# Loading the next x chunk and making its moments in the middle of a step, in a normalised graph layer

## The chip, the cores and the metric

The kernel runs on one core of one Trainium2 chip. The metric is the device time of a run in microseconds. All inputs and the output are fp32 and lie in HBM.

## What is computed

Sizes: x is 4096 x 256, adj is 4096 x 4096, W is 256 x 256, b has 256 elements.

```python
h = relu(layernorm(x))                      # over the 256 columns, eps 1e-5
rowsum = adj.sum(axis=1)
d = where(rowsum > 0, rowsum ** -0.5, 0)
out = relu((d[:, None] * adj * d[None, :]) @ h @ W + b)
return x + out
```

## The kernel before

**Tiling.** The contraction over the 4096 columns of adj runs in 8 steps (k = 0 to 7) of 512 columns, that is four tiles (j) of 128. The output rows are 8 panels (i) of 512. In step k the kernel goes over the 8 panels; the pair (k, i) has the running number g = 8k + i and one slot of adj transposed, `adj_t[g]`, 128 x 2048 fp32, 1 MiB. A panel in this text is one such pair: 24 matmuls of 512 columns (4 tiles, 2 halves of the 256 features, and 3 products: high part by high part, high by low, low by high, so that fp32r matmuls give nearly fp32 accuracy).

**What is made for a panel.** ACT rounds slot g from `at` to `hi` (`round_slot`, L186), DVE makes `lo = at - hi` (`subtract`, L273), and PE multiplies (L364 to L366). `hi` and `lo` are rings of 2, so slot g is rounded once panel g - 2 is done. `at` is a ring of 4: SP loads slot g once `subtract(g - 4)` is done. Panels i >= 2 go to one of two `moved` PSUM buffers and are added to `acc` by DVE (`gather`, L281 and L284); panels 0 and 1 stay in PSUM (`held`).

**What is made for a step.** Each tile j of 128 columns needs `G[j] = s[j] * relu(x - mean)`, in a high and a low part, with `s = d * rstd`:
- the row sums of adj: SP loads `nat`, half a row block of 1 MiB each, two for a tile (m = 2j, 2j + 1; ring of 4), and ACT sums each (`sum_nat`, L180). The nats of step k + 1 are spread over step k, one in each slot: in slot q of step k it is m = 8(k + 1) + q.
- the x chunk c = k of 4 tiles: SP loads it into `h[c % 2]` (`load_x`, L140 and L141, which waits until G of chunk c - 2, the former user of that buffer, is made: `G_ready >= 4(c - 1)`). DVE makes the statistics (`take_stats`, L258, four instructions), POOL the mean and rstd of the whole chunk (`moments`, L217 to L230, nine small instructions in a chain), and per tile POOL makes d and s (`scale_of`, L232), ACT centres (`centre`, L191, which waits for the moments of its chunk) and DVE makes G (`make_G`, L264 and L266).

**The order written out.** Every engine runs one list in order, and a wait holds everything behind it on that engine.
- SP: x chunk 0, the first eight nats, then for each step the x chunk of the next step, and for each q the slot g = 8k + q followed by the nat of that q.
- ACT: for each q `round_slot(g)`, `sum_nat`, and after an odd nat `centre`.
- POOL: for each step `moments(k)`, then `scale_of` for its four tiles.
- DVE: in step k, at q = 0 first `take_stats(k + 1)`; then for each q `gather(k, q)`, `subtract(g + 2)`, and at q = 1, 3 and 5 `make_G` of tiles 4k + 4, 4k + 5 and 4k + 6. At q = 7 the order is `gather(k, 7)`, `make_G(4k + 7)`, `subtract`. So the last G of a step is made only when the last panel of the step before it has been gathered.
- PE: panels in order; the first panel of a step waits for each tile's G, the others for `hi` and `lo` alone. In the last step each panel is also projected with W (L378).

Of the kernel before, what the change touches and what calls it, by code (L numbers as in the profile page):

```python
# [20 lines left out]
BW = PW // P  # L21
SW = 4
# [9 lines left out]
def build(nc, x, adj, adj_t, w, b, out):  # L32
# [5 lines left out]
    STEPS = NB // SW  # L38
# [12 lines left out]
    with ExitStack() as ctx:  # L51
# [73 lines left out]
        def nats_after(k, q):  # L125

            m = 2 * SW * (k + 1) + q * NATS
            return range(m, m + NATS) if k < LAST else range(0)

        def fresh_x(k):  # L130

            return k * SW // BW if k * SW % BW == 0 else None

        def slot_done(g):
            return SLOT_PANELS * (g + 1)

        @block.sync
        def _(sp):
            def load_x(c):
                at_least(sp, G_ready, BW * (c - 1))  # L140
                sp.dma_start(h[c % 2][:, :, :], x[c]).then_inc(x_landed[c % 2], DMA)  # L141

            def load_nat(m):
                at_least(sp, nat_summed, m - LN + 1)
                sp.dma_start(nat[m % LN][:, :], adj_rows[m // 2, m % 2]).then_inc(nat_landed[m % LN], DMA)

            def load_slot(g):
                at_least(sp, lo_ready, g - LA + 1)
                sp.dma_start(at[g % LA][:, :, :], adj_t[g]).then_inc(at_landed[g % LA], DMA)

            load_x(0)
            for m in range(2 * SW):
                load_nat(m)
            for k in range(STEPS):
                if k < LAST and fresh_x(k + 1) is not None:
                    load_x(fresh_x(k + 1))
                if k == LAST:
                    sp.dma_start(w_sb[:, :, :], w.rearrange("(f p) n -> p f n", p=P)).then_inc(w_landed, DMA)
                    sp.dma_start(b_sb[:, :], b.partition_broadcast(P)).then_inc(b_landed, DMA)
                for q in range(SLOTS):  # L160
                    load_slot(SLOTS * k + q)
                    for m in nats_after(k, q):
                        load_nat(m)
            sp.wait_ge(nat_summed, 2 * NB)
            for i in range(LN):
                sp.dma_start(x_out[i], x[i]).then_inc(x_out_landed[i], DMA)
            for i in range(NP):
                sp.wait_ge(out_ready, i + 1)
                sp.dma_start(out[i], x_out[i % LN]).then_inc(stored[i % LN], DMA)
                if i + LN < NP:  # L170
                    sp.wait_ge(stored[i % LN], DMA)
                    sp.dma_start(x_out[i % LN], x[i + LN]).then_inc(x_out_landed[i % LN], DMA)
            for e in range(LN):
                sp.wait_ge(stored[e], DMA * (NP // LN))
# [30 lines left out]
        @block.gpsimd  # L205
        def _(pool):
            step = [0]

            def then(ins):
                step[0] += 1  # L210
                ins.then_inc(pool_step, 1)
                pool.wait_ge(pool_step, step[0])

            then(nc.gpsimd.memset(minus_half[:, :], -0.5))

            def moments(c):
                tiles = slice(c * BW, (c + 1) * BW)  # L217
                pool.wait_ge(stats_made, BW * (c + 1))
                then(nc.gpsimd.tensor_tensor(out=mean2[:, :], in0=stats[:, :, 1], in1=stats[:, :, 4], op=ALU.add))
                nc.gpsimd.tensor_scalar(minus_mean[:, tiles], mean2[:, :], -0.5, None, ALU.mult)  # L220
                then(nc.gpsimd.tensor_tensor(out=mean_dif[:, :], in0=stats[:, :, 1], in1=stats[:, :, 4],
                                             op=ALU.subtract))
                nc.gpsimd.tensor_tensor(out=m2[:, :], in0=stats[:, :, 2], in1=stats[:, :, 5], op=ALU.add)
                then(nc.gpsimd.tensor_tensor(out=mean_dif2[:, :], in0=mean_dif[:, :], in1=mean_dif[:, :],
                                             op=ALU.mult))
                nc.gpsimd.tensor_scalar(m2_eps[:, :], m2[:, :], 1.0 / D, EPS, ALU.mult, ALU.add)
                then(nc.gpsimd.tensor_scalar(mean_dif2[:, :], mean_dif2[:, :], 0.25, None, ALU.mult))
                then(nc.gpsimd.tensor_tensor(out=var[:, :], in0=mean_dif2[:, :], in1=m2_eps[:, :], op=ALU.add))
                nc.gpsimd.tensor_tensor(out=rstd[:, tiles], in0=var[:, :], in1=minus_half[:, :],  # L229
                                        op=ALU.pow).then_inc(rstd_ready, 1)  # L230

            def scale_of(j):  # L232
                one = slice(j, j + 1)
                pool.wait_ge(nat_summed, 2 * (j + 1))
                then(nc.gpsimd.tensor_tensor(out=row_sum[:, one], in0=part[:, j, 0:1], in1=part[:, j, 1:2],  # L235
                                             op=ALU.add))
                nc.gpsimd.tensor_scalar(row_pos[:, one], row_sum[:, one], 0.0, None, ALU.is_gt)
                then(nc.gpsimd.tensor_scalar(row_safe[:, one], row_sum[:, one], TINY, None, ALU.max))
                then(nc.gpsimd.tensor_tensor(out=row_pow[:, one], in0=row_safe[:, one], in1=minus_half[:, 0:1],  # L239
                                             op=ALU.pow))  # L240
                then(nc.gpsimd.tensor_tensor(out=d[:, one], in0=row_pow[:, one], in1=row_pos[:, one], op=ALU.mult))
                pool.wait_ge(rstd_ready, j // BW + 1)
                nc.gpsimd.tensor_tensor(out=s[:, one], in0=d[:, one], in1=rstd[:, one],  # L243
                                        op=ALU.mult).then_inc(s_ready, 1)

            for k in range(STEPS):
                if fresh_x(k) is not None:
                    moments(fresh_x(k))
                for j in range(SW * k, SW * (k + 1)):
                    scale_of(j)  # L250

        @block.vector
        def _(dve):
            def take_stats(c):
                dve.wait_ge(x_landed[c % 2], DMA * (c // 2 + 1))
                at_least(dve, rstd_ready, c)
                for t in range(BW):
                    nc.vector.bn_stats(stats[:, t, :], h[c % 2][:, t, :]).then_inc(stats_made, 1)  # L258

            def make_G(j):  # L260
                own = h[j // BW % 2][:, j % BW, :]
                dve.wait_ge(h_ready, j + 1)
                dve.wait_ge(s_ready, j + 1)
                nc.vector.tensor_scalar(G[:, j, 0, :], own, s[:, j:j + 1], None, ALU.mult).then_inc(G_hi_made, 1)  # L264
                dve.wait_ge(G_hi_made, j + 1)
                nc.vector.scalar_tensor_tensor(out=G[:, j, 1, :], in0=own, scalar=s[:, j:j + 1],  # L266
                                               in1=G[:, j, 0, :].bitcast(F32), op0=ALU.mult,
                                               op1=ALU.subtract).then_inc(G_ready, 1)

            def subtract(g):  # L270
                dve.wait_ge(hi_ready, g + 1)
                at_least(dve, panel_done, slot_done(g - RING))
                nc.vector.tensor_tensor(out=lo[g % RING][:, :, :], in0=at[g % LA][:, :, :],  # L273
                                        in1=hi[g % RING][:, :, :].bitcast(F32),
                                        op=ALU.subtract).then_inc(lo_ready, 1)
# [31 lines left out]
            take_stats(0)  # L307
            for j in range(SW):
                make_G(j)
            subtract(0)  # L310
            subtract(1)
            for k in range(LAST):
                fresh = fresh_x(k + 1)
                for q in range(SLOTS):
                    g = SLOTS * k + q
                    if fresh is not None and q == 0:
                        take_stats(fresh)
                    for i in range(SLOT_PANELS * q, SLOT_PANELS * (q + 1)):
                        if i >= HELD:
                            gather(k, i)  # L320
                    if q == SLOTS - 1:
                        for m in nats_after(k, q):
                            if m % 2:
                                make_G(m // 2)
                    subtract(g + 2)
                    if q < SLOTS - 1:
                        for m in nats_after(k, q):
                            if m % 2:
                                make_G(m // 2)
# [87 lines left out]
```

## Time and profile before

| | us |
|---|---|
| median of three runs (lowest, highest) | 446.4 (445.77, 447.8) |
| the profiled execution | 447.77 |
| its span, first to last instruction | 446.0 |
| PE busy in it | 391.5 (88%) |
| DVE busy | 265.4 (60%) |
| ACT busy | 258.4 (58%) |
| POOL busy | 80.5 (18%) |
| mean granted TensorE clock | 0.971 |
| HBM traffic over the span | 330 GB/s |

Busy time is that of one profiled execution. Matmuls overlap in the records (each lasts 0.39 us and the next starts 0.23 us after it), so the busy share of PE doesn't say how near it is to its peak; the starts of matmuls do.

### The profile page before, as it was taken

The page shows a single profiled execution, that of the slowest core. Times are in us where ns is not written, and L with a number is a line of the kernel's source. Part 1 is how long each engine was busy: PE and PEld are TensorE (multiplying, and loading weights), DVE is VectorE, ACT ScalarE, POOL GpSimd, SP SyncE. Part 2 cuts the span into 40 slices and gives each one's busy share as a digit, 9 for nine tenths or more (in the row PEclk, how much of TensorE's full clock was granted, in tenths as well). Part 3 has the DMA queues.
Part 4 walks back from the last instruction along what each step waited for, and adds up shares of the span by engine and source line. Part 5 has one row for each costly group of instructions (what it writes and reads, how often), then busy time and mean ns, then how long its engine had stood idle before and what let it go on. Part 6 is the DMA issues. An engine that isn't in the chain of part 4 may idle for free.

```text
span 446.0 us, 4572 instructions
## 1 busy us (share of the span) xinstructions
PE 391.5 (88%) x1664; PEld 321.6 (72%) x1664; DVE 265.4 (60%) x250; ACT 258.4 (58%) x225; POOL 80.5 (18%) x269
## 2 busy tenths in 40 slices
PE   0019999979997999899997999799979999999995
PEld 0008788858885888678885888588868888888884
DVE  1133677557774467557754678356755777487745
ACT  4875877467767477567746776757756753221100
POOL 2323111321103111311122020311131110000000
PEclk9999999989997999989998999899998999999999
DMA  8999999999996899889996999699978655663222
GB/s 342 423 419 422 420 421 424 416 420 420 403 391 262 355 384 384 333 343 381 384 383 276 397 384 378 252 406 384 388 309 359 242 189 190 247 272 141 96 94 94
DMA packets 22325, 147.48 MB, mean 331 GB/s; under 512 B 2464, under 2 KB 2848, under 8 KB 5920
## 3 DMA queue, kind: packets, MB, share of 16 engines
q1 hardware_dynamic: 22304, 147.20, 82.7%
q8 instruction: 13, 0.21, 0.2%
q14 instruction: 8, 0.07, 0.0%
HBM read 143.00 MB, written 4.19 MB: 330 GB/s over the span
## 4 chain that ended last, share of the span: by engine, by line
PE 70%; ACT 7%; DVE 6%; DMA 6%; issue 5%; POOL 4%; SPq 0%; ACTq 0%
PE moved L364 21%; PE moved L365 20%; PE moved L366 20%; PE held L378 6%; ACT hi L186 6%; DVE lo L273 4%; DMA at<-in_adj_t 3%; DMA nat<-in_adj 3%; DVE stats L258 2%; POOL rstd L229 2%; ACT nat L180 1%; PE held L366 1%; PE held L365 1%; PE held L364 1%; POOL minus_mean L220 0%
## 5 line engine op out<-in xcount | busy, mean ns | idle before, releaser
L273 DVE TENSOR_TENSOR lo<-at,hi 128x2048 fp32r<-128x2048 f32 x64 | 146.7, 2292 | 83.1 <-ACT hi L186 83.1
L186 ACT CAST hi<-at 128x2048 fp32r<-128x2048 f32 x64 | 122.0, 1906 | 116.8 <-PE moved L366 107.7
L364 PE MATMUL moved<-hi,G 128*128 128x512 f32 x384 | 155.8, 406 | 17.0 <-DVE lo L273 17.0
L365 PE MATMUL moved<-lo,G 128*128 128x512 f32 x384 | 153.7, 400 | 0.0
L366 PE MATMUL moved<-hi,G 128*128 128x512 f32 x384 | 153.5, 400 | 0.0
L180 ACT ACTIVATE nat<-nat 128x2048 f32<-128x2048 f32 x64 | 122.3, 1912 | 8.1 <-DMA nat<-in_adj 7.8
L364 PEld LDWEIGHTS moved<-hi,G 128*128 128x128 f32 x384 | 74.7, 194 | 35.5 <-issue 19.8
L366 PEld LDWEIGHTS moved<-hi,G 128*128 128x128 f32 x384 | 74.7, 194 | 16.2
L365 PEld LDWEIGHTS moved<-lo,G 128*128 128x128 f32 x384 | 74.7, 195 | 15.8
L284 DVE TENSOR_TENSOR acc<-moved,acc 128x1024 f32<-128x1024 f32 x42 | 51.4, 1224 | 53.1 <-PE moved L366 53.1
L364 PE MATMUL held<-hi,G 128*128 128x512 f32 x128 | 51.0, 399 | 32.2 <-DVE lo L273 32.2
L364 PEld LDWEIGHTS held<-hi,G 128*128 128x128 f32 x128 | 24.7, 193 | 37.3 <-issue 32.2
L365 PE MATMUL held<-lo,G 128*128 128x512 f32 x128 | 50.7, 396 | 0.0
L366 PE MATMUL held<-hi,G 128*128 128x512 f32 x128 | 50.7, 396 | 0.0
L235 POOL TENSOR_TENSOR row_sum<-part 128x1 f32<-128x1 f32 x32 | 10.4, 326 | 190.8 <-ACT nat L180 190.8
L191 ACT ACTIVATE h<-h,minus_mean 128x256 f32<-128x256 f32 x32 | 16.0, 499 | 34.0 <-POOL rstd L229 34.0
L378 PE MATMUL held<-w_sb,acc 128*128 128x256 f32 x128 | 28.8, 379 | 0.0
L365 PEld LDWEIGHTS held<-lo,G 128*128 128x128 f32 x128 | 24.7, 193 | 5.2
L366 PEld LDWEIGHTS held<-hi,G 128*128 128x128 f32 x128 | 24.6, 192 | 5.2
L378 PEld LDWEIGHTS held<-w_sb,acc 128*128 128x128 f32 x128 | 24.3, 190 | 3.5
L264 DVE TENSOR_SCALAR G<-h,s 128x256 fp32r<-128x256 f32 x32 | 11.1, 348 | 20.1 <-POOL s L243 20.1
L239 POOL TENSOR_TENSOR row_pow<-row_safe,minus_half 128x1 f32<-128x1 f32 x32 | 18.2, 568 | 2.7
(26 smaller groups left out, 126.0 us busy)
## 6 DMA issues: line engine op xcount, KB each, us to landing
nat<-in_adj SPq DMA_DIRECT2D x64, 1024.0 KB, 8.4
at<-in_adj_t SPq DMA_DIRECT2D x64, 1024.0 KB, 6.1
h<-in_x SPq DMA_DIRECT2D x8, 512.0 KB, 9.8
nat<-in_x SPq DMA_DIRECT2D x8, 512.0 KB, 4.6
out<-nat SPq DMA_DIRECT2D x8, 512.0 KB, 2.6
w_sb<-in_w SPq DMA_DIRECT2D x1, 256.0 KB, 9.7
b_sb<-in_b SPq DMA_DIRECT2D x1, 128.0 KB, 9.6
```

What stands on the lines that cost most here:

```text
L180: nc.scalar.activation(nat[m % LN][:, :], nat[m % LN][:, :], ACT.Copy, accum_out=part[:, m // 2, m % 2:m % 2 + 1]).then_inc(nat_summed, 1)
L186: nc.scalar.copy(hi[g % RING][:, :, :], at[g % LA][:, :, :]).then_inc(hi_ready, 1)
L191: nc.scalar.activation(own, own, ACT.Relu, bias=minus_mean[:, j:j + 1]).then_inc(h_ready, 1)
L235: then(nc.gpsimd.tensor_tensor(out=row_sum[:, one], in0=part[:, j, 0:1], in1=part[:, j, 1:2], op=ALU.add))
L239: then(nc.gpsimd.tensor_tensor(out=row_pow[:, one], in0=row_safe[:, one], in1=minus_half[:, 0:1], op=ALU.pow))
L264: nc.vector.tensor_scalar(G[:, j, 0, :], own, s[:, j:j + 1], None, ALU.mult).then_inc(G_hi_made, 1)
L273: nc.vector.tensor_tensor(out=lo[g % RING][:, :, :], in0=at[g % LA][:, :, :], in1=hi[g % RING][:, :, :].bitcast(F32), op=ALU.subtract).the ...
L284: nc.vector.tensor_tensor(out=acc[:, i, :, :], in0=moved[n % ROT][:, :, :], in1=acc[:, i, :, :], op=ALU.add).then_inc(taken, 1)
L364: nc.tensor.matmul(into[:, f, :], big, hi[g % RING][:, t, :], start=begins, stop=False)
L365: nc.tensor.matmul(into[:, f, :], big, lo[g % RING][:, t, :], start=False, stop=False)
L366: mm = nc.tensor.matmul(into[:, f, :], small, hi[g % RING][:, t, :], start=False, stop=ends)
L378: mm = nc.tensor.matmul(held[i % HELD][:, a, t * D:(t + 1) * D], acc[:, i, f, tile * P:(tile + 1) * P], w_sb[:, f, :], start=(f == 0), sto ...
```

## The change

SP loads x chunk 1 right after the first eight nats (where it was before), and from then on the chunk of two steps on, `load_x(k + 2)`, in slot q = 1 of step k: behind slot 8k + 1 and ahead of the nat of q = 1. DVE makes its statistics at the start of q = 4 of step k, ahead of `gather(k, 4)`, and POOL its moments between the third and the fourth `scale_of` of step k + 1's tiles. In the prologue DVE makes the statistics of chunk 1 after G of tile 1, and POOL its moments after `scale_of(1)`. The wait inside `load_x` is as it was; for c = k + 2 it reads `G_ready >= 4(k + 1)`. No instruction is added or removed.

```diff
             load_x(0)
             for m in range(2 * SW):
                 load_nat(m)
+            load_x(1)
             for k in range(STEPS):
-                if k < LAST and fresh_x(k + 1) is not None:
-                    load_x(fresh_x(k + 1))
...
                 for q in range(SLOTS):
                     load_slot(SLOTS * k + q)
+                    if q == 1 and k + 2 < STEPS:
+                        load_x(k + 2)
                     for m in nats_after(k, q):
                         load_nat(m)
...
             for k in range(STEPS):
-                if fresh_x(k) is not None:
-                    moments(fresh_x(k))
+                if k == 0:
+                    moments(0)
                 for j in range(SW * k, SW * (k + 1)):
                     scale_of(j)
+                    if k == 0 and j == 1:
+                        moments(1)
+                    if j == SW * k + 2 and 1 <= k < LAST:
+                        moments(k + 1)
...
             take_stats(0)
             for j in range(SW):
                 make_G(j)
+                if j == 1:
+                    take_stats(1)
...
             for k in range(LAST):
-                fresh = fresh_x(k + 1)
                 for q in range(SLOTS):
                     g = SLOTS * k + q
-                    if fresh is not None and q == 0:
-                        take_stats(fresh)
+                    if q == 4 and k + 2 < STEPS:
+                        take_stats(k + 2)
```

## Rows read from the trace of the kernel before

**Rows 1.** Waits over the whole span: waiter, releaser, total us, times, longest us.
```profile
ACT h L191 <- POOL rstd L229: 34.0, 7, 5.0
PE moved L364 <- DVE lo L273: 17.0, 7, 2.8
```

**Rows 2.** Chain that ended last: start us, length us, what; restarts of PE.
```profile
46.36 0.47 PE moved L364
...
92.90 0.76 PE moved L364
...
136.43 1.90 ACT hi L186
138.36 2.30 DVE lo L273
140.80 0.76 PE moved L364
...
286.56 0.49 PE moved L364
...
334.70 0.77 PE moved L364
```

**Rows 3.** Timeline of PE: start us, length us, line; panel 16, and before the stall.
```profile
126.99 0.39 PE L364 MATMUL held<-hi,G 128*128 128x512 f32 x1
...
137.65 0.39 PE L366 MATMUL held<-hi,G 128*128 128x512 f32 x1
```

**Rows 4.** Timeline of DVE at the end of panel 15 (tile 11's G).
```profile
127.19 1.23 DVE L284 TENSOR_TENSOR acc<-moved,acc 128x1024 f32<-128x1024 f32 x1 [1.15 <-PE moved L366]
...
128.72 0.48 DVE L266 SCALAR_TENSOR_TENSOR G<-h,s,G 128x256 fp32r<-128x256 f32 x1
```

**Rows 5.** Timeline of SP's DMA issues: slots 17 and 18.
```profile
109.75 0.33 SPq L149 DMA_DIRECT2D at<-in_adj_t  x1
...
115.19 0.33 SPq L149 DMA_DIRECT2D at<-in_adj_t  x1
```

**Rows 6.** Timelines of SP, DVE and ACT at the start, when the queue is empty.
```profile
0.72 0.38 SPq L141 DMA_DIRECT2D h<-in_x  x1
...
4.11 1.40 DVE L258 BATCH_NORM_STATS2 stats<-h 128x6 f32<-128x256 f32 x4 [4.11 <-DMA h<-in_x]
...
6.69 1.91 ACT L180 ACTIVATE nat<-nat 128x2048 f32<-128x2048 f32 x1 [4.69 <-DMA nat<-in_adj]
...
9.18 1.91 ACT L180 ACTIVATE nat<-nat 128x2048 f32<-128x2048 f32 x1 [0.49 <-DMA nat<-in_adj]
```

**Rows 7.** Stretches: PE, PEld, DVE, ACT, POOL busy, clock, DMA share, GB/s.
```profile
46.40:81.30 34.90, 34.90 (x154) 28.93 (x155) 24.09 (x21) 25.63 (x23) 6.00 (x18) 1.00 1.01 420
...
140.80:147.00 6.20, 6.20 (x15) 4.85 (x16) 3.04 (x3) 3.52 (x4) 2.00 (x6) 0.51 0.83 320
```

**Rows 8.** Timelines of ACT, POOL, DVE and PE in the prologue.
```profile
27.87 1.90 ACT L186 CAST hi<-at 128x2048 fp32r<-128x2048 f32 x1 [1.36 <-DMA at<-in_adj_t]
...
26.19 0.19 POOL L235 TENSOR_TENSOR row_sum<-part 128x1 f32<-128x1 f32 x1 [3.01 <-ACT nat L180]
...
27.97 0.19 POOL L243 TENSOR_TENSOR s<-d,rstd 128x1 f32<-128x1 f32 x1
...
38.45 0.20 POOL L219 TENSOR_TENSOR mean<-stats 128x4 f32<-128x4 f32 x1 [10.30 <-DVE stats L258]
...
41.52 0.19 POOL L235 TENSOR_TENSOR row_sum<-part 128x1 f32<-128x1 f32 x1
...
28.65 0.48 DVE L266 SCALAR_TENSOR_TENSOR G<-h,s,G 128x256 fp32r<-128x256 f32 x1
...
32.19 0.76 PE L364 MATMUL held<-hi,G 128*128 128x512 f32 x1 [32.19 <-DVE lo L273]
...
45.51 0.39 PE L366 MATMUL held<-hi,G 128*128 128x512 f32 x1
```

**Rows 9.** Timeline of DVE in slot q = 5 of step 1 (tile 10's G).
```profile
118.31 2.29 DVE L273 TENSOR_TENSOR lo<-at,hi 128x2048 fp32r<-128x2048 f32 x1 [0.78 <-ACT hi L186]
...
121.75 1.22 DVE L284 TENSOR_TENSOR acc<-moved,acc 128x1024 f32<-128x1024 f32 x1 [0.36 <-PE moved L366]
```

More of the change, by code:

```diff
@@ L128, in nats_after @@
             return range(m, m + NATS) if k < LAST else range(0)
-        def fresh_x(k):
-            return k * SW // BW if k * SW % BW == 0 else None
         def slot_done(g):
```

## The prediction

> **What bounds the kernel now.** I read the waits first. PE waits seven times in the middle for `lo`, 17.0 us in all, the longest 2.8 us; ACT waits seven times for POOL's rstd, 34.0 us in all, 5.0 at the longest [rows 1]. The chain that ended last joins the two: the statistics of the next chunk are taken at the first slot of a step, POOL makes nine small instructions of them, ACT can't centre and so can't round the slot behind it until 136.43, DVE subtracts from 138.36, and PE restarts at 140.80 [rows 2]. Panel 16, the first of step 2, started at 126.99, and the last matmul of panel 17 at 137.65 [rows 3]. A panel at full clock is 5.44 us (SP issues one slot per panel, 115.19 - 109.75 [rows 5]), so PE would have gone on at 126.99 + 10.88 = 137.87, and the stall is 2.93 us start to start. Behind it the granted clock is 0.51, TensorE's lower level, 1.2 GHz, for some 6 us [rows 7]. Between restarts the trace has 46.54 us (46.36 to 92.90), then 47.90; from the first restart to the last it is 334.70 - 46.36 = 288.34 in six periods [rows 2]. The first of them shows no slow clock (1.00 to 81.3 [rows 7]), so six clean ones would be 279.2, and the slow clock cost 9.1 in five of them, 1.8 each. A stall is thus worth 2.9 + 1.8 = 4.7 us, at the six steps 1 to 6; in step 0 the like wait is mostly hidden behind the slow first panels. The rest is PE at its pace. DMA is no limit: 16.5 MiB per step (8 slots, 8 nats, half a MiB of x) at the 420 GB/s of a full queue [rows 7] take 2.50 us per MiB, 41.2 us, against 43.5 for eight panels.
>
> **The statistics and the moments.** Moved to q = 4 and between two `scale_of`, they leave the chain. DVE's four instructions, 1.40 us [rows 6], now lie ahead of `gather(k, 4)`. Between a subtract that starts at 118.31 and the next gather at 121.75 DVE has 0.36 us free in a slot with a G [rows 9], as q = 3 is, so the gather comes some 1.1 us late; the subtract behind it has over a microsecond before PE wants it (2.3 of subtract behind 1.1 + 1.2 in a panel of 5.44), so 0. POOL has a `scale_of` of 2.0 us every 10.9 us, and the moments' 3.1 us (38.45 to 41.52 [rows 8]) fit between: 0. If these covers failed, each would cost at most its own part, six times 1.1 us for DVE and six times 3.1 for POOL; I give them no share of the range, since the free time stands in the rows.
>
> **The load, and the queue behind it.** This is the step that decides. `load_x(k + 2)` overwrites the buffer of chunk k, so it waits for `G_ready >= 4(k + 1)`, the last G of step k itself. That G is made at the end of the DVE list of step k - 1, behind the gather of its last panel. For step 2 it is made by 128.72 + 0.48 = 129.20, the gather having started at 127.19 [rows 4]. SP comes to this wait long before: slot 17, ahead of it, is issued at 109.75, and slot 18, behind it, at 115.19 [rows 5]. So SP stands at the wait for some 19 us, and nat 25, slot 18 and all that follows stand behind it. Before, the x load with its older chunk never waited. The queue drains, and from 129.20 SP issues x, nat 25, slot 18, nat 26, slot 19 in one burst into an empty queue.
>
> What such a burst takes stands at the start of the trace, in the same order of sizes: x issued at 0.72 is used at 4.11, the MiB behind it at 6.69, the next at 9.18, so 3.39, 5.97 and 8.46 us after the first issue [rows 6]. Nat 25 lands at 129.2 + 6.0 = 135.2, its sum (2.0) and the centring (0.4) end at 137.6; slot 18 lands at 137.7. Both let ACT round slot 18 from 137.7 instead of 136.43. From there to PE it is 140.80 - 136.43 = 4.37 us [rows 2], so PE restarts at 142.06: the stall is 4.2 us instead of 2.9, **+1.26 us**. The wait for POOL is gone and a wait for DMA has taken its place, a little longer. The price of the restart has bounds on both sides: if slot and nat landed as soon as the first MiB alone (5.97), the stall would be set by the nat's sum, about the same 137.6, so at least +1.2 unless the nat too comes sooner; and if x and nat shared the queue evenly with the slot, the nat would come up to 2.5 us later, +3.7. I take +1.26, the row in the same order. After the burst DMA brings two MiB in 5.0 us, a panel takes 5.44, so slot 19 is in time by half a microsecond and later ones by more: no second stall.
>
> The Trainium skill, DMA: Bandwidth & Descriptors, Anatomy of one DMA, gives a transfer 2.0 us fixed plus its bytes at 436 GB/s, fitted on another issuing path; as an estimate that makes the 2.5 MiB of the burst 8.0 us, where the start of this trace has 8.46 [rows 6]. By the page the slot would be 0.5 us sooner and the five stalls together 2 us cheaper, but the sum goes by the row.
>
> This wait exists for k = 0 to 5; x chunk 8 isn't there. So it gives five stalls (steps 1 to 5): 5 x 1.26 = **+6.3 us**. At step 6 nothing waits any more, neither for POOL nor for SP: one stall of 2.9 and its slow clock of 1.7 go, **-4.6 us**.
>
> **The slow clock.** Five longer idle times (4.0 instead of 2.8 us) are each followed by slow matmuls. The rows before have 0 (first period), 1.4 (second), 1.8 on average. I take 1.9, **+0.5 us** for five. The bounds are 0 and about 3 each, that is -9 and +6 in all. The Trainium skill, TensorE: Matmul & The Clock Gate, Part 1, says that the chip watches activity in periods that run free of the program, so that the count of slow matmuls varies from run to run; the unequal costs here agree, and no term hangs on it.
>
> **The prologue.** `take_stats(1)` now stands on DVE between G of tile 1 and G of tile 2, and `moments(1)` on POOL ahead of `scale_of(2)`. Both wait for x chunk 1, which SP issues after the eight nats and ahead of slot 0. Slot 0 lands at 27.87 [rows 8], one MiB behind x, so x lands at 27.87 - 2.50 = 25.4. Then 1.4 of statistics (26.8), 3.1 of moments (29.9), two `scale_of` of 2.0 each (26.19 to 28.16 [rows 8]; 33.9), and 1.0 to the end of G of tile 3 (28.16 to 29.13 [rows 8]; 34.9). Before, that G was there at 29.13. The two subtracts are behind it on DVE, and 2.4 later PE starts: 37.3 instead of 32.19. The first two panels took 32.19 to 45.51 + 0.23, 13.55 us with their slow clock [rows 8], so panel 2 starts at 50.85. x chunk 2 waits for G of tile 3 as well (34.9), and slot 2 is at PE 8.46 + 4.37 later, 47.8: hidden. Panel 2 started at 46.36 before [rows 2], so **+4.5 us**. Bounds: 3.5 if the first panels see less of the slow clock, 5.5 if more.
>
> **Sum.** +4.5 + 6.3 + 0.5 - 4.6 = +6.7 us. On the profiled execution's own terms its span goes from 446.0 to 452.7 and its time from 447.8 to 454.5. That execution lies 1.4 us over the median of the three runs, 446.4, to which I add the same: **453.1 us**.
>
> **Rivals.**
> - *The stalls go, as the moved moments allow* (faster, 4%). Mechanism: SP doesn't stand long enough at the wait for slot 18 to be late. It decides at one point: the last G of a step would have to be there 4.2 us before 129.20. Then six stalls of 2.9 and their slow clock (9.1 + 1.7) go and the start stays: 446.4 - 17.6 - 10.8 + 4.5 = 422.5. Against it: that G stands behind the gather of panel 15, which PE ends at 127.2 [rows 4].
> - *The restart is no dearer than POOL's chain* (about the same, 8%). If the burst let ACT round 1.3 us sooner, the stall stays 2.9, and the sum is +4.5 - 4.6: 446.3. It needs nat 25 within 4.7 us of the first issue, where the start had 5.97 [rows 6].
> - *The longer idle time brings two slow stretches each* (slower still, 10%), as one period had about 2.9 (140.80 to 147.00 at 0.51 [rows 7]): 5 x 1.1 more, or the shared queue with up to 2.5 more a stall: 458 to 466.
> - The forecast: 78%, its own range 450 to 457.
>
> **How the numbers follow.** The range leaves out the faster case, most of the equal one and the far end of the slower: 449.5 to 458.5. A measurement of this kernel can tell about 0.5% from no change, 2.2 us; slower by more than that (over 448.6) takes the forecast and the slow rival, 88%; same 8%; faster 4%.
>
> **What would show it.** PE's first matmul at 37.3; restarts of PE behind `lo` at steps 1 to 5 alone, near 98.6 and then every 47.7 us plus the slow clock, each with 4.0 us idle before it; ACT's wait for POOL's rstd gone, and instead five waits of ACT for the nat of about 6 us; SP's x load right behind the last G of a step, with 15 us and more without an issue before it, and a hole in the DMA share at each step end up to the fifth; nothing at step 6. If SP's slot 18 is issued before the last G of its step, the prediction is wrong at its root; if PE restarts less than 12.5 us after that G, the burst was overpriced.

## The result and the profile after

The changed kernel takes 457.1 us (median of 4 runs, 456.25 to 457.13), against 447.1 for the kernel before (median of 4 runs on the same chip). The ratio is 1.022, 95% interval 1.020 to 1.024: slower, as forecast, and by 10 us where 6.7 were forecast. The 457.1 lie inside the range of 449.5 to 458.5, but 0.1 over the 457 at which the forecast's own range ends. The profiled execution took 456.25 us, its span 454.4; in the other three the span was 455.3.

The page of the profile after: busy time in tenths of 40 equal slices, the granted clock of PE, and the DMA rate.

```profile
PE   0007999959997999969996999969999999999995
...
PEclk9999999989999799979999899969999999999999
...
GB/s 345 425 337 341 425 420 340 169 423 423 420 92 400 422 424 278 216 427 423 419 65 417 419 423 246 297 426 423 418 423 420 413 299 198 206 303 138 94 92 92
```

Five dips of PE are left, in slices 9, 13, 18, 22 and 27, and each has a hole in the DMA rate ahead of it (169, 92, 216, 65 and 246 GB/s). The slices after the last dip, the place of step 6, show none.

The waits of the profile after, over the whole span (waiter, releaser, total us, times, longest), those of the engines and then SP's:

```profile
ACT nat L177 <- DMA nat<-in_adj: 49.7, 22, 6.4
PE held L366 <- DVE lo L274: 37.2, 1, 37.2
PE moved L366 <- DVE lo L274: 21.7, 5, 5.2
...
SPq L145 <- DVE lo L274: 188.5, 43, 6.9
SPq L137 <- DVE G L267: 111.3, 6, 19.1
```

ACT's seven waits for POOL's rstd (34.0 us [rows 1]) are gone, as the change wants. In their place ACT waits 49.7 us for nats, against 7.8 us before. PE waits five times instead of seven, and 21.7 us instead of 17.0. The last row is the cause: SP stands six times at `load_x`, 19.1 us at the longest, for the last G of a step; the kernel before has no such row.

The chain that ended last around step 2 (start us, length us, what):

```profile
133.24 0.24 PE moved L368
133.54 1.11 issue
134.65 0.36 DVE G L265
135.03 0.50 DVE G L267
135.54 0.33 SPq L137
135.91 0.43 SPq L141
136.39 7.59 DMA at<-in_adj_t
144.00 1.91 ACT hi L183
145.93 2.30 DVE lo L274
148.37 0.77 PE moved L366
```

This is the answer to [rows 2]: the way to the restart no longer leads over statistics and POOL, but from the end of a panel over the gather (it runs from 133.50 for 1.23 us and stands under "issue" here), G, SP and a transfer of slot 18.

SP's issues and ACT's work at the same place, and the stretches before the burst, in it and after the restart (PE, PEld, DVE, ACT, POOL busy, clock, DMA share, GB/s):

```profile
135.54 0.33 SPq L137 DMA_DIRECT2D h<-in_x  x1
135.91 0.43 SPq L141 DMA_DIRECT2D nat<-in_adj  x1
136.39 0.43 SPq L145 DMA_DIRECT2D at<-in_adj_t  x1
136.86 0.43 SPq L141 DMA_DIRECT2D nat<-in_adj  x1
...
141.54 1.92 ACT L177 ACTIVATE nat<-nat 128x2048 f32<-128x2048 f32 x1 [6.07 <-DMA nat<-in_adj]
...
144.00 1.90 ACT L183 CAST hi<-at 128x2048 fp32r<-128x2048 f32 x1
...
128.00:135.40 7.40, 7.40 (x35) 6.11 (x34) 5.38 (x5) 5.66 (x4) 0.81 (x3) 1.00 0.02 7
135.50:144.00 8.50, 8.50 (x40) 6.98 (x38) 2.30 (x2) 2.41 (x4) 0.29 (x2) 1.00 0.89 349
148.37:154.00 5.63, 5.63 (x14) 4.47 (x15) 3.06 (x3) 4.42 (x6) 0.38 (x2) 0.53 1.01 423
```

For at least 7.4 us the DMA engines are idle (share 0.02) while PE runs on what it has. Then nine transfers are issued in a row. The nat is there 6.00 us after the first issue and slot 18 after 8.44 (136.39 + 7.59 in the chain), where the start of the trace before had 5.97 and 8.46 [rows 6]. The two ways to ACT end together: the nat's sum and the centring are done at 143.94, the slot lands at 143.98. PE restarts 12.83 us after x is issued; the prediction had 12.86. Behind the restart the granted clock is 0.53 for 5.6 us, close to TensorE's lower level, 1.2 GHz.

All five restarts in the timeline of PE (in brackets the idle time before):

```profile
98.98 0.67 PE L366 MATMUL moved<-hi,G 128*128 128x512 f32 x1 [5.25 <-DVE lo L274]
...
148.37 0.77 PE L366 MATMUL moved<-hi,G 128*128 128x512 f32 x1 [4.03 <-DVE lo L274]
...
199.08 0.77 PE L366 MATMUL moved<-hi,G 128*128 128x512 f32 x1 [4.41 <-DVE lo L274]
...
249.56 0.77 PE L366 MATMUL moved<-hi,G 128*128 128x512 f32 x1 [3.95 <-DVE lo L274]
...
298.83 0.77 PE L366 MATMUL moved<-hi,G 128*128 128x512 f32 x1 [4.02 <-DVE lo L274]
```

### The profile page after: what moved, and what is told of

The parts are those of the page before. It is cut to its first block, busy times and chain, and to the rows that moved or that the text cites. A ratio compares the mean times of both kernels' runs of the same rounds, so it can differ in the third digit from the quotient of the medians.

```text
span 454.4 us, 4572 instructions
## 1 busy us (share of the span) xinstructions
PE 390.3 (86%) x1664; PEld 321.3 (71%) x1664; DVE 264.4 (58%) x250; ACT 260.6 (57%) x225; POOL 91.2 (20%) x269
## 3 DMA queue, kind: packets, MB, share of 16 engines
HBM read 143.00 MB, written 4.19 MB: 324 GB/s over the span
## 4 chain that ended last, share of the span: by engine, by line
PE 74%; DMA 13%; DVE 5%; ACT 3%; issue 2%; POOL 1%; SPq 1%; POOLq 0%; DVEq 0%
PE moved L366 20%; PE moved L367 20%; PE moved L368 20%; DMA at<-in_adj_t 9%; PE held L380 6%; DVE lo L274 3%; PE held L366 3%; PE held L367 3%; PE held L368 3%; DMA nat<-in_adj 3%; ACT hi L183 2%; DMA h<-in_x 2%; SPq L141 1%; DVE G L267 1%; DVE G L265 0%
## 5 line engine op out<-in xcount | busy, mean ns | idle before, releaser
L366 PE MATMUL moved<-hi,G 128*128 128x512 f32 x384 | 155.9, 406 | 21.7 <-DVE lo L274 21.7
L177 ACT ACTIVATE nat<-nat 128x2048 f32<-128x2048 f32 x64 | 122.4, 1913 | 50.0 <-DMA nat<-in_adj 49.7
L265 DVE TENSOR_SCALAR G<-h,s 128x256 fp32r<-128x256 f32 x32 | 11.1, 348 | 18.4 <-POOL s L240 18.4
L259 DVE BATCH_NORM_STATS2 stats<-h 128x6 f32<-128x256 f32 x32 | 11.2, 413 | 10.2 <-DMA h<-in_x 10.2
## 6 DMA issues: line engine op xcount, KB each, us to landing
w_sb<-in_w SPq DMA_DIRECT2D x1, 256.0 KB, 13.4
```

The costliest lines, as they stand in the source:

```text
L177: nc.scalar.activation(nat[m % LN][:, :], nat[m % LN][:, :], ACT.Copy, accum_out=part[:, m // 2, m % 2:m % 2 + 1]).then_inc(nat_summed, 1)
L366: nc.tensor.matmul(into[:, f, :], big, hi[g % RING][:, t, :], start=begins, stop=False)
```

## The experiments

My theory was this: SP stands at the wait of `load_x`, the queue drains, and what stood behind the wait comes late; the statistics and moments in the middle of a step cost nothing there; the prologue costs by itself. The rivals are in the expectations. From here on, a *gap* is the time between the starts of two matmuls with a wait between them, less the 0.227 us that lies between two starts at full clock. The *slow clock* is the sum of the same excess over all slower matmuls up to the next gap.

**Only the load moved.**

```diff
+            load_x(1)
             for k in range(STEPS):
-                if k < LAST and fresh_x(k + 1) is not None:
-                    load_x(fresh_x(k + 1))
...
                     load_slot(SLOTS * k + q)
+                    if q == 1 and k + 2 < STEPS:
+                        load_x(k + 2)
```

> The kernel before with only SP's order changed as in the change (x chunk two steps on at q = 1, behind slot 8k + 1); statistics and moments stay at the first slot of the next step. Theory (SP stands at the wait for the last G of the step, and the nat and slot behind it come late): PE stalls at steps 1 to 5 of about 4.3 us each as in the changed kernel, one of 2.8 at step 6 where POOL's chain is still in the way, PE starts at 32.2 as before; about 456 us (before 447.1 + 5 x 1.6 for the stalls + 1 or so of slow clock). Rival (the loss comes from the statistics and moments in the middle of the step, which collide with DVE's other work): nothing of that is moved here, so six stalls of 2.8 us and 447 us.

Measured: 458.5 us, ratio 1.025 [1.023, 1.027]. The waits:

```profile
PE held L365 <- DVE lo L274: 32.0, 1, 32.0
...
PE moved L365 <- DVE lo L274: 25.5, 7, 5.3
ACT h L192 <- POOL rstd L230: 7.9, 2, 4.9
```

The load alone makes the whole loss in the middle. POOL's chain, though it lies where it lay, hardly shows any more: ACT waits for rstd twice (steps 0 and 6) instead of seven times, since at the other steps the nat is later still. So the two waits don't add; the later one sets the end. The rival falls: by it this run, with statistics and moments unmoved, would have taken 447. The 458.5 lie 2.5 over the expectation, mostly from slow clock: behind the gaps it is 14.1 us in this trace and 11.1 in that of the kernel before, 3 us more where 1 was allowed for. The gap in step 0 also grew, from 0.6 to 1.2 us.

**The same wait on another queue.** POOL issues chunks 2 to 7, with the same wait for G, behind its last `scale_of`; SP has no wait on G. The lines taken out of SP's list and the semaphore of its own that DVE waits for aren't shown.

```diff
                     scale_of(j)
+                    if j == SW * k + SW - 1 and k + 2 < STEPS:
+                        pool.wait_ge(G_ready, BW * (k + 1))
+                        nc.gpsimd.dma_start(h[k % 2][:, :, :], x[k + 2]).then_inc(x_late[k % 2], DMA)
```

> The changed kernel, but x chunks 2 to 7 are issued by POOL, behind the last scale_of of the step, with the same wait for the last G; so x starts at the same moment and only what stood behind it on SP is free. Theory: SP issues nat and slot as before, no DMA wait and no POOL wait is left in the middle, PE has no stall after its start at 37.2; 457.1 - 22.5 of stalls - about 11 of slow clock = 423.5 us (421 to 427). Rival (x itself, landing late in the step, or its traffic, makes the stall): as the changed kernel, 457.

Measured: 423.3 us, ratio 0.947 [0.945, 0.949]. The waits (engines, then SP's queue):

```profile
PE held L371 <- DVE lo L279: 37.4, 1, 37.4
POOL h L249 <- DVE G L272: 35.5, 6, 6.9
...
SPq L146 <- DVE lo L279: 286.2, 60, 10.9
```

x is issued 0.3 us after the last G, after the same wait as in the changed kernel; it is POOL that stands, and nobody is behind it in those microseconds. PE doesn't wait once between its start and the last panels. x even lands later than in the changed kernel, 8.1 to 9.4 us after its issue in steps 1 to 5 instead of 3.1 to 3.9, while SP's transfers keep the DMA engines full (share 0.99 to 1.01 in three of these stretches). This separates the transfer from its place in a queue: x was never late, what stood behind it was.

**One slot later.**

```diff
-                    if q == 1 and k + 2 < STEPS:
+                    if q == 2 and k + 2 < STEPS:
```

> The changed kernel with load_x(k + 2) at q = 2, one slot later; the wait and its end are the same, only what stands behind it is one panel further from its use. Theory: slot 8k + 3 and nat 8k + 10 are first in the queue behind x and land 8.5 to 9.7 us after the last G; ACT may round slot 8k + 3 from about 8.9 us after that G, so the stall is 0 to 0.8 us; with no slow clock 424 us, with some 424 to 430. Rival (the price is DMA's restart out of an empty queue, whatever stands behind it): a stall of the same 4 us one panel later, 457.

Measured: 423.7 us, ratio 0.948 [0.945, 0.950]. SP's waits and its burst at step 2:

```profile
SPq L137 <- DVE G L267: 81.6, 6, 13.7
...
128.68 0.33 SPq L137 DMA_DIRECT2D h<-in_x  x1
129.05 0.43 SPq L141 DMA_DIRECT2D nat<-in_adj  x1
129.53 0.43 SPq L145 DMA_DIRECT2D at<-in_adj_t  x1
```

SP still stands for 81.6 us in all, and there is still a burst, but what is behind the wait is now one panel (5.44 us) further from its use, and PE has no gap over 0.3 us. A long wait of a queue costs nothing by itself; it costs what its end is late for the first thing behind it.

**Where the wait is always met.** The same line with q == 5.

> The changed kernel with load_x(k + 2) at q = 5, behind slot 8k + 5, which SP issues only after subtract(8k + 1), and that comes behind the last G of the step: the wait is always met. Theory: SP never stands, the queue never runs dry, no stall from the start at 37.2 on; 423.5 us (421 to 426). Rival (with the stalls gone something else bounds, the queue at 16.5 MiB a step or DVE's statistics): a step of more than 43.6 us, 428 us or more.

Measured: 422.8 us, ratio 0.946 [0.944, 0.948]. SP has no wait on G any more. As the statistics and moments lie where the change put them, this run also shows that their new places cost nothing in the middle, and that without stalls PE is still the limit (restarts none, granted clock 0.999).

**One MiB less in front of the slot.**

```diff
                     load_slot(SLOTS * k + q)
-                    if q == 1 and k + 2 < STEPS:
-                        load_x(k + 2)
                     for m in nats_after(k, q):
                         load_nat(m)
+                    if q == 1 and k + 2 < STEPS:
+                        load_x(k + 2)
```

> The changed kernel with the nat of q = 1 ahead of load_x(k + 2) instead of behind it; all else as it is, the wait too. Theory (the stall is what stands between the last G and the landing of slot 8k + 2): one MiB less is in front of that slot, so it lands some 6.0 us after the last G instead of 8.5 to 9.7, the idle time of PE falls from 4.3 to about 1.7 us at steps 1 to 5, and 457.1 falls by 5 x 2.7 = 13.4 to 444, or to 438 if the shorter idle time brings less slow clock. Rival (a restart costs the same whatever is in it): 457.

Measured: 433.1 us, ratio 0.970 [0.967, 0.972]. ACT and PE at step 2:

```profile
132.67 1.91 ACT L177 ACTIVATE nat<-nat 128x2048 f32<-128x2048 f32 x1
...
138.79 1.91 ACT L183 CAST hi<-at 128x2048 fp32r<-128x2048 f32 x1 [3.72 <-DMA at<-in_adj_t]
...
143.18 0.47 PE L366 MATMUL moved<-hi,G 128*128 128x512 f32 x1 [1.54 <-DVE lo L274]
```

ACT rounds the slot 5.96 us after the issue of x at 132.83, and the five gaps add up to 8.9 us instead of 22.5: 13.6 less, as expected (13.4). But the span of the profiled execution fell by 22.0 us, and the median by 24. Most of the rest is the slow clock, 9 us less: it followed the first gap (2.1 us) with 1.7 us and none of the four of 1.7. So this run came out below both ends of its expectation, and the step that missed is how much slow clock a shorter gap brings.

**Only the prologue.** The kernel before with `take_stats(1)` behind G of tile 1 and `moments(1)` behind `scale_of(1)`.

> The kernel before with only the prologue changed: statistics of chunk 1 behind G of tile 1, its moments behind scale_of(1); the later chunks stay at the first slot of a step. Theory: PE starts at 37.2 instead of 32.2, the 0.5 us wait of step 0 goes, six stalls of 2.8 stay: 447.3 + 3.6 to 4.5 = 451 us. Rival (the later start is hidden, since the kernel meets its DMA pace anyway): 447.

Measured: 451.9 us (449.7 to 452.35), ratio 1.010 [1.007, 1.014]: +4.4 us. PE starts at 37.4, the short gap of step 0 is gone, six gaps of 2.93 stay. The profiled execution, 449.7, is the fastest of the four; one of its gaps has no slow clock behind it.

**x at q = 5 and the old prologue.**

> x at q = 5 and the statistics and moments of chunks 2 to 7 in the middle of a step as in the run before with x at q = 5, but chunk 1 treated as in the kernel before (statistics at the first slot of step 0, moments ahead of scale_of(4)). Theory: PE starts at 32.2, its short wait in step 0 stays, and no stall follows: 422.8 - 3.6 to 4.5 = 419 us. Rival (DMA limits the first steps, where the queue is full to 134 us in the kernel before): the earlier start is lost again, 423.

Measured: 418.98 us (418.97 to 419.00), ratio 0.938 [0.935, 0.940]. PE starts at 32.2, has one wait of 1.5 us in step 0 and none in the steps after it. Against the run with x at q = 5 and the new prologue it is 3.9 us faster: that is the price of the prologue where nothing else stalls. This version beats both kernels: what the change does in the middle of a step is worth 28 us, once the load stands where its wait is met and the prologue is left alone.

**The wait ends sooner.** Two kernels that keep SP's order of the change, load and wait at q = 1, and make the last G of a step earlier on DVE: ahead of `gather(k, 7)` (the lines below), and, in the second, between `gather(k, 6)` and the subtract.

```diff
+                    if q == SLOTS - 1:
+                        for m in nats_after(k, q):
+                            if m % 2:
+                                make_G(m // 2)
                     for i in range(SLOT_PANELS * q, SLOT_PANELS * (q + 1)):
                         if i >= HELD:
                             gather(k, i)
-                    if q == SLOTS - 1:
...
```

> The changed kernel, SP's order kept with load_x(k + 2) at q = 1, but DVE makes the last G of a step ahead of gather(k, 7) instead of behind it. Theory (the stall's length is set by when that G is made): the G no longer stands behind the end of the last panel and a gather of 1.23 us, it is made some 2.2 us sooner, the extra gap before PE's restart falls from 4.2 - 5.4 to 2.0 - 3.2 us at steps 1 to 5; 457.1 - 11 = 446 us with the slow clock kept, down to 435 if the shorter idle time brings none. Rival (the restart has a price of its own from the moment the queue is empty, whenever the wait ends): the same gap and 457.

Measured: 438.7 us, ratio 0.981 [0.973, 0.988]; the profiled execution took 436.1. The gaps are 2.3, 1.8, 3.4, 1.9 and 3.3 us, 12.7 in all instead of 22.5, and hardly any slow clock. Of the 11 us by which the gaps were expected to shrink, 9.8 came. In the two longer ones, at steps 3 and 5, the nat landed 7.4 us after x was issued and the slot behind it 10.1 and 9.9 us after, instead of about 6.0 and 8.4: the whole burst came some 1.5 us late. At step 3 it is the slot that releases ACT, 0.25 us after the centring:

```profile
174.20 0.33 SPq L137 DMA_DIRECT2D h<-in_x  x1
174.57 1.52 SPq L141 DMA_DIRECT2D nat<-in_adj  x1
176.14 0.43 SPq L145 DMA_DIRECT2D at<-in_adj_t  x1
...
181.62 1.92 ACT L177 ACTIVATE nat<-nat 128x2048 f32<-128x2048 f32 x1 [5.12 <-DMA nat<-in_adj]
...
184.28 1.90 ACT L183 CAST hi<-at 128x2048 fp32r<-128x2048 f32 x1 [0.25 <-DMA at<-in_adj_t]
```

The nat's issue took 1.52 us where others take 0.43. But at step 5 the nat's issue took 0.43 and only that of the slot behind it 0.98, and both landed as late, so the cause stays open. The wide interval goes with the clock: executions at 0.999 and 0.998 took 436.0 and 436.1, one at 0.991 took 441.2 and one at 0.981 took 444.2.

> The changed kernel with SP's order kept, but the last G of a step made at q = 6, between gather(k, 6) and the subtract, some 5.3 us sooner than in the changed kernel. Theory: that is more than the 4.2 us (5.4 in the first) which the wait may end sooner before slot 8k + 2 is late; no stall, or 0.1 in the first; 423 to 425 us. Rival as above: 457; a part of the gap left (x and nat in front of the slot still cost): 430 or more.

Measured: 423.7 us, ratio 0.947 [0.945, 0.950]. SP's wait for G:

```profile
SPq L137 <- DVE G L267: 84.4, 6, 15.7
```

SP still stands six times, and x, nat and slot go out in the same order and the same kind of burst, only 5.4 us (one panel) earlier. In the middle PE has no gap over 0.2 us, and nothing is left of the loss.

## Why the prediction was right, and where its terms were off

The excess over full clock, read from the starts of PE's matmuls, before and after:

| us | before | after | difference | predicted |
|---|---|---|---|---|
| first matmul of PE | 32.19 | 37.24 | +5.05 | +5.1 |
| slow clock in the first panels | 2.66 | 1.87 | -0.8 | 0 |
| gap in step 0 | 0.6 | 0 | -0.6 | -0.6 |
| gaps, steps 1 to 6 | 17.5 (six) | 22.5 (five) | +5.0 | +3.4 |
| slow clock behind all gaps | 11.1 | 11.0 | -0.1 | -1.2 |
| sum | | | +8.6 | +6.7 |
| span | 446.0 | 454.4 | +8.4 | +6.7 |

- **Reading the wait** (right, shown): SP stands for the last G of the step for 19.1 us where 19 were read off, and three kinds of run take the loss away, each by another way: another queue for the same wait, another place behind which it stands, and an earlier end of it.
- **The price of a burst** (right in three of five): gaps of 4.19, 4.11 and 4.18 us against the predicted 4.19 (the prediction's 12.86 us from the last G to the restart hold 0.03 of rounding: 8.46 and 4.37 are 12.83). Those at steps 1 and 3 were 5.41 and 4.57. In them slot 8k + 2 landed 9.7 and 8.8 us after x was issued instead of 8.4. That is 1.6 us of the difference in the table, the largest miss of a term. The first gap of the run with the load alone is as long (5.47), so the burst of step 1 is dearer in both kernels. But slots came as late in other steps too (9.9 and 9.7 us at steps 3 and 5 of the last run); why, no run shows.
- **The slow clock** (mis-sized by 1.1 us): I took 1.9 us behind each gap, and it was 2.2 on average (1.5 to 2.8). So the mechanism of the slower rival, more slow clock behind a longer gap, was at work in part, at a quarter of its price (0.3 us a gap where it had 1.1). The other three executions are 0.9 us longer at a clock of 0.966 instead of 0.970, which fits more of the same; they have no trace.
- **Step 6** (right): no gap there, and 2.9 of gap and 1.7 of slow clock are gone.
- **The prologue** (right): PE's start was forecast to 0.1 us. The runs price it at +4.4 (alone, on the kernel before) and +3.9 (on the version with x at q = 5); the forecast had 4.5 with a low bound of 3.5. In the profiled execution of the changed kernel it is +3.7, as the first panels saw 0.8 less of the slow clock. SP's stand in step 0, one of the six, is hidden there as forecast.
- **The covers** (right): with x at q = 5 the moved statistics and moments show no gap at all.
- The Trainium skill's fixed 2.0 us plus bytes at 436 GB/s (DMA: Bandwidth & Descriptors, Anatomy of one DMA) gave, as an estimate, 8.0 us for the burst; the bursts of the changed kernel took 8.4 to 9.7, so the row was the better price.
- **The rivals**: the stalls didn't go in the change as made. That rival was said to hold if the last G came 4.2 us earlier; 2.4 us earlier left gaps of 1.8 to 3.4, 5.4 us earlier left none over 0.2. The price given for that rival, 422.5, is what the runs without stalls and with the new prologue measured (422.8 to 423.7). The rival of an unchanged time needed the nat within 4.7 us of the first issue; in the five bursts it took 5.9 to 6.3.
- **The number**: the forecast of 453.1 is 4.0 us short. 1.7 of them are the difference of the spans (in the table the gaps are 1.6 and the slow clock 1.1 too low, and the first panels 0.8 too high; that errors of both signs met is luck). The rest is which executions are compared: the profiled one of the kernel before lay above its median and was taken down by 1.4, while the profiled one of the changed kernel lies 0.85 under its median.

## What to carry to other kernels

When a load is moved forward in an issuing queue, read its own wait first: a buffer of two that is refilled two steps ahead is free only when its present user is done, and everything behind the load in that queue inherits that wait. Put it behind something that can only be issued once the wait is met, or on a queue where nobody is behind it; the length of the stand itself says nothing, what counts is how late its end is for the first thing behind it. Two waits on different paths to the same instruction don't add, so a cured one may leave the time to the other.

## What the hardware showed that was not expected

- The slow clock behind a gap goes with the length of the gap, but not by it alone. Gaps of 4.1 to 5.4 us were followed by 1.5 to 2.8 us of excess in all five cases of the changed kernel, and gaps of 2.9 by 1.4 to 3.0 in twelve of thirteen cases (six before, five of six with the prologue alone, one with the load alone); seven gaps of 1.7 to 1.9 (four with the nat ahead, one with x at q = 5 and the old prologue, two with G ahead of the gather) were followed by 0.1 or none. In between, 2.1 and 2.3 us brought 1.7 and 0.5. But two gaps of 3.3 and 3.4 us in the run with G ahead of the gather had none either, and two other executions of that kernel, at clocks of 0.991 and 0.981, were 5 and 8 us longer. A stall of 1.7 us thus cost 1.7 here, and one of 2.9 in most cases 4.3 to 5.9.
- The landing of the same burst isn't constant: the nat behind x landed 5.7 to 7.4 us after x was issued, the slot behind both 8.3 to 10.1, and single issues on SP inside a burst took up to 1.52 us instead of 0.43.
